# Parts of the output normalisation moved from VectorE to ScalarE and GpSimd in an RWKV layer, with a new order of steps

**Trace summary.** The page is one execution under the profiler, slowest core; times in us unless marked ns, Lnnn a source line. Parts: engine busy times, 40 slices in busy tenths (PEclk is TensorE's granted clock), DMA queues, the critical chain, the costliest instruction groups (busy, mean ns, idle before and its releaser), DMA issues.

```text
span 226.1 us, 3460 instructions; the slowest of 8 cores (222.3 to 226.1 us)
## 1 busy us (share of the span) xinstructions
PE 201.4 (89%) x1118; PEld 129.1 (57%) x1118; DVE 171.1 (76%) x291; ACT 107.1 (47%) x291; POOL 131.6 (58%) x133
## 2 busy tenths in 40 slices
PE   7598899939995988998898779899999989999994
PEld 2354777815663656766666247367754644847753
DVE  0745424999999999999899889999999911766014
ACT  2220471554373155776554549567866462154420
POOL 0407618265957799993979646985979924301000
PEclk9799996985997999999997999999999999999999
DMA  5999109962388478424852497978840100001002
GB/s 142 275 325 334 77 12 244 258 146 62 74 203 272 111 186 222 115 63 104 179 122 69 103 254 198 235 134 239 226 103 2 46 0 4 0 0 49 0 0 93
DMA packets 9954, 29.86 MB, mean 132 GB/s; under 512 B 1904, under 2 KB 3568, under 8 KB 8912
## 3 DMA queue, kind: packets, MB, share of 16 engines
q1 hardware_dynamic: 9072, 25.08, 44.0%
q10 hardware_dynamic: 864, 4.56, 6.0%
HBM read 10.69 MB, written 1.05 MB: 52 GB/s over the span
## 4 chain that ended last, share of the span: by engine, by line
PE 58%; DVE 14%; issue 8%; DMA 7%; ACT 6%; POOL 6%; SPq 1%; ACTq 0%; POOLq 0%; DVEq 0%
PE ps_a L431 20%; DVE state L925 8%; PE ps_k L431 5%; PE ps_d L494 5%; PE ps_a L598 5%; PE ps_d L431 5%; PE ps_y L542 4%; DMA state<-v_late 3%; DMA c_first<-in_first 3%; PE ps_d L587 3%; POOL state L1085 2%; DVE state L912 2%; PE ps_a L468 2%; PE ps_a L525 2%; PE ps_f L551 1%
## 5 line engine op out<-in xcount | busy, mean ns | idle before, releaser
L1085 POOL TENSOR_TENSOR state<-state,pr 128x1024 f32<-128x1024 f32 x32 | 69.5, 2179 | 14.6 <-DVE state L925 9.7
L925 DVE TENSOR_TENSOR_SCAN state<-ps_k,c_later,state 128x256 f32<-128x256 f32 x64 | 42.6, 730 | 0.0
L925 DVE TENSOR_TENSOR_SCAN state<-ps_k,carried,state 128x256 f32<-128x256 f32 x64 | 42.3, 727 | 0.0
L912 DVE TENSOR_TENSOR state<-state,ps_k 128x1024 f32<-128x1024 f32 x32 | 38.1, 1206 | 4.8 <-ACT ps_k L736 3.6
L542 PE MATMUL ps_y<-state,c_later 128*32 128x256 f32 x256 | 20.1, 404 | 2.5 <-POOL state L1085 2.0
L431 PE MATMUL ps_k<-mixed_k,W_Wk 128*128 128x256 f32 x64 | 18.7, 447 | 0.0
L431 PE MATMUL ps_a<-mixed_r,W_Wr 128*128 128x256 f32 x64 | 18.0, 431 | 0.0
L431 PEld LDWEIGHTS ps_k<-mixed_k,W_Wk 128*128 128x128 f32 x64 | 13.9, 223 | 3.4 <-issue 1.1
L431 PE MATMUL ps_a<-mixed_v,W_Wv 128*128 128x256 f32 x64 | 15.2, 387 | 0.7 <-POOL mixed_v L1066 0.7
L431 PEld LDWEIGHTS ps_a<-mixed_r,W_Wr 128*128 128x128 f32 x64 | 13.4, 217 | 3.8 <-issue 1.5
L431 PEld LDWEIGHTS ps_a<-channel,W_fWk 128*128 128x128 f32 x128 | 14.8, 192 | 1.4 <-issue 1.4
(11 more groups left out here) (118 smaller groups left out, 344.2 us busy)
## 6 DMA issues: line engine op xcount, KB each, us to landing
state<-v_first SPq DMA_DIRECT2D x16, 514.0 KB, 5.7
state<-v_late SPq DMA_DIRECT2D x16, 514.0 KB, 4.6
W_Wv<-in_Wv ACTq DMA_DIRECT2D x1, 1024.0 KB, 11.4
...
```

What stands on the lines that cost most here:

```text
L912: nc.vector.tensor_tensor(four, four, ps_k[par][:, 0:N].unsqueeze(1).to_broadcast([P, Q, N]), ALU.mult)\
L925: nc.vector.tensor_tensor_scan(column, ps_k[par][:, N:2 * N], column, (s0, carried)[b][:, g, i, q:q + 1], ALU.mult, ALU.add)\
L1085: nc.gpsimd.tensor_tensor(before(n), before(n), pr[:, s % 2, :].unsqueeze(1).to_broadcast([P, Q, N]), ALU.mult).then_inc(rs_set, 1)
```

**Timings so far.**

| what | value |
|---|---|
| measured times | lowest 227.94 us, median 228.6 us |
| profiled execution | 227.86 us |
| its span on the slowest core | 226.1 us (eight cores 222.3 to 226.1 us) |
| busy over the span | PE 201.4, DVE 171.1, POOL 131.6, ACT 107.1 us |
| busy in 60 to 180 us, the sum of six stretches of 20 us | DVE 116.7, PE 108.7, POOL 95.1, ACT 70.1 us |
| first scan on VectorE | 40.8 us |
| idle of VectorE at the product with v rows and at the normalisation (0 to 226 us) | 0.4 and 6.8 us, the latter 6.2 us once |

**Reference program.**

```python
sx = shifted(xa) - xa                       # xa = layer norm of x
xv = xa + sx * (maa_v + mv)                 # the same for w, k, r, g
w = exp(-exp(time_decay + tanh(xw @ decay_w1) @ decay_w2))
r, k, v = xr @ Wr.T, xk @ Wk.T, xv @ Wv.T   # per head of 16
g = silu(xg @ Wg.T)

def step(s, inp):                           # scan over 512 positions
    k_l, v_l, w_l, r_l = inp
    a = k_l[..., :, None] * v_l[..., None, :]
    out = einsum('bhs,bhst->bht', r_l, faaaa * a + s)
    return a + w_l[..., None] * s, out

y = ((y - gm) * rsqrt(gv + EPS)) * gn_w + gn_b   # per head of 16
x = x + y * g @ Wo.T
xc = layer norm of x                        # then the channel mix:
x = x + sigmoid(xr2 @ fWr.T) * (square(relu(xk2 @ fWk.T)) @ fWv.T)
```

**Change tried.** For the groups 0 to 6, the product of the head sums with v is no longer one VectorE instruction but a ScalarE copy out of PSUM and a GpSimd multiply, and the normalisation likewise: a ScalarE copy that scales by `gn_w`, then a GpSimd multiply (a new step, `scaled`). Group 7 keeps both on VectorE. In the second half, the v mix is split as those of r and g already are: ScalarE adds the offset, GpSimd multiplies by `sx`. The order of all steps is a new one, of which the first lines, the piece around group 4's normalisation and the end are shown.

```diff
@@ -43,13 +43,15 @@
 KINDS = ("w", "k", "v", "r", "g")
 
 VECTOR_TURNS = (2, 3)
-MIX_BY_ACT = ((1, "r"), (1, "g"))
+MIX_BY_ACT = ((1, "v"), (1, "r"), (1, "g"))
 NORM_BY_ACT = {1: (2, 3), 2: (0, 1)}
 SHIFT_BY_POOL = {1: (0, 2, 3), 2: (0, 1)}
 BLEND_BY_ACT = (0, 1)
 LOW_BY_ACT = (1,)
 READ_BY_DVE = ()
 SUM_BY_ACT = range(GROUPS)
+VALUE_BY_POOL = range(GROUPS - 1)
+SPREAD_BY_POOL = range(GROUPS - 1)
 VECS = ("ln1_w", "ln1_b", "ln2_w", "ln2_b", "maa_x", "maa_w", "maa_k", "maa_v", "maa_r", "maa_g",
         "time_decay", "faaaa", "gn_w", "gn_b", "fmaa_k", "fmaa_r")
 EARLY = 4
@@ -66,83 +68,81 @@
...
-        ("stats", 1, 0), ("warm", 4), ("fetch", 0, 0, 0), ("fetch", 0, 0, 1), ("stats", 1, 1), ("norm", 1, 0),
-        ("norm", 1, 1), ("turn", 1, 0), ("shift", 1, 0), ("turn", 1, 1), ("shift", 1, 1), ("fetch", 0, 0, 2),
...
-        ("reduce", 5, 0), ("spread", 4), ("shift", 2, 0), ("stats", 2, 1), ("reduce", 5, 1), ("reduce", 5, 2),
-        ("project", 1, 1, "g"), ("reduce", 5, 3), ("gated", 4), ("first", 1, 2, 1), ("blend", "fmaa_r", 0),
-        ("read", 1, 2, 0), ("kv", 1, 2, 1), ("sum_y", 5), ("head_sums", 5), ("rows", 5, 1), ("project", 1, 2, "r"),
...
-        ("reduce", 7, 2), ("head_sums", 7), ("sum_y", 7), ("reduce", 7, 3), ("warm", 4), ("centre", 7),
-        ("variance", 7), ("out", 2, (0, 1, 2)), ("spread", 7), ("out", 3, (0, 1, 2)), ("blend", "fmaa_k", 1),
-        ("gated", 7), ("out", 2, (3,)), ("stats", 2, 2), ("fetch", 1, 3, 0), ("out", 3, (3,)), ("key", 1),
-        ("turn", 2, 2), ("stats", 2, 3), ("rows", 7, 0), ("norm", 2, 2), ("norm", 2, 3), ("fetch", 1, 3, 1),
-        ("rows", 7, 1), ("shift", 2, 2), ("fetch", 1, 3, 2), ("turn", 2, 3), ("blend", "fmaa_k", 2),
-        ("blend", "fmaa_r", 2), ("value", 1), ("receptance", 2), ("shift", 2, 3), ("key", 2), ("key", 3),
-        ("receptance", 3), ("blend", "fmaa_r", 3), ("blend", "fmaa_k", 3), ("fetch", 1, 3, 3), ("value", 2),
-        ("value", 3),
+        ("fetch", 0, 0, 0), ("warm", 1), ("fetch", 0, 0, 1), ("stats", 1, 0), ("fetch", 0, 0, 2), ("stats", 1, 1),
+        ("warm", 4), ("warm", 2), ("norm", 1, 0), ("norm", 1, 1), ("turn", 1, 0), ("turn", 1, 1), ("shift", 1, 0),
...
+        ("reduce", 5, 1), ("load", 2), ("out", 1, (0, 1, 2, 3)), ("first", 1, 1, 3), ("spread", 4), ("norm", 2, 0),
+        ("slot", 1, 2, 0), ("fade", 1, 2), ("rows", 5, 0), ("scaled", 4), ("read", 1, 1, 3), ("turn", 2, 0),
+        ("first", 1, 2, 0), ("gated", 4), ("kv", 1, 2, 1), ("project", 1, 1, "g"), ("head_sums", 5), ("shift", 2, 0),
...
+        ("receptance", 1), ("reduce", 7, 2), ("reduce", 7, 3), ("fetch", 1, 3, 0), ("sum_y", 7), ("head_sums", 7),
+        ("centre", 7), ("warm", 4), ("variance", 7), ("out", 2, (0, 1, 2)), ("spread", 7), ("gated", 7),
+        ("out", 3, (0, 1, 2)), ("out", 2, (3,)), ("stats", 2, 2), ("out", 3, (3,)), ("stats", 2, 3), ("load", 3),
+        ("norm", 2, 2), ("key", 1), ("norm", 2, 3), ("turn", 2, 2), ("shift", 2, 2), ("rows", 6, 1), ("turn", 2, 3),
+        ("fetch", 1, 3, 1), ("rows", 7, 0), ("blend", "fmaa_k", 2), ("fetch", 1, 3, 2), ("blend", "fmaa_r", 2),
+        ("value", 1), ("shift", 2, 3), ("key", 2), ("scaled", 7), ("receptance", 2), ("receptance", 3),
+        ("blend", "fmaa_r", 3), ("blend", "fmaa_k", 3), ("key", 3), ("value", 2), ("value", 3), ("fetch", 1, 3, 3),
+        ("rows", 7, 1),
@@ -274,7 +274,7 @@
 
         diag_set, diag_full, dv_set, y_set, cen_full, yc_set, sq_set, var_full = map(
             sem, ("diag_set", "diag_full", "dv_set", "y_set", "cen_full", "yc_set", "sq_set", "var_full"))
-        first_rs_set, newton_set = map(sem, ("first_rs_set", "newton_set"))
+        first_rs_set, newton_set, sums_set, spread_set = map(sem, ("first_rs_set", "newton_set", "sums_set", "spread_set"))
         hvar_set, hrs_set, rep_set, rs_full, yn_set, z_set, yg_set = map(
             sem, ("hvar_set", "hrs_set", "rep_set", "rs_full", "yn_set", "z_set", "yg_set"))
 
@@ -749,6 +749,12 @@
                 act.wait_ge(scan_set, Q * n + Q)
                 nc.scalar.activation(carried[:, g, i, :], columns(n)[:, :, N], ACT.Copy).then_inc(carry_set, 1)
 
+            def head_sums(s):
+                if s not in VALUE_BY_POOL:
+                    return
+                act.wait_ge(diag_full, s + 1)
+                nc.scalar.activation(diag[:, :], ps_f[:, 0:N], ACT.Copy).then_inc(sums_set, 1)
+
             def sum_y(s):
                 if s not in SUM_BY_ACT:
                     return
@@ -776,6 +782,12 @@
                     nc.scalar.activation(fin_s[:, P * t:P * t + P].rearrange("p (a h e) -> p a h e", a=HG, h=HG),
                                          head_rs[:, t, :].unsqueeze(1).unsqueeze(3).to_broadcast([P, HG, HG, 2]), ACT.Copy)\
                         .then_inc(rep_set, 1)
+
+            def scaled(s):
+                if s not in SPREAD_BY_POOL:
+                    return
+                act.wait_ge(rs_full, s + 1)
+                nc.scalar.activation(fin_s[:, :], ps_f[:, 0:N], ACT.Copy, scale=half_gn[:, 0, s % G:s % G + 1]).then_inc(spread_set, 1)
 
             def gated(s):
                 if s == GROUPS - 1:
@@ -806,9 +818,9 @@
                 act.dma_start(W[n][:, :, :], dram[n]).then_inc(big_in[n], 16)
             act.wait_ge(small_in["first"], 16)
             steps = {"turn": turn, "norm": norm, "shift_scaled": shift_scaled, "low_rank": low_rank, "mix": mix, "blend": blend, "decay": decay,
-                     "project": project, "fade": fade, "first": first, "carry": carry, "sum_y": sum_y, "centre": centre,
+                     "project": project, "fade": fade, "first": first, "carry": carry, "head_sums": head_sums, "sum_y": sum_y, "centre": centre,
                      "variance": variance,
-                     "spread": spread, "gated": gated, "receptance": receptance,
+                     "spread": spread, "scaled": scaled, "gated": gated, "receptance": receptance,
                      "key": key}
             for stage, *at in order:
                 if stage in steps:
@@ -934,6 +946,8 @@
                                                ALU.mult, ALU.mult).then_inc(diag_set, 1)
 
             def head_sums(s):
+                if s in VALUE_BY_POOL:
+                    return
                 dve.wait_ge(diag_full, s + 1)
                 dve.wait_ge(v_rows_in[s % 2], 16 * 2 * Q * (s // 2 + 1))
                 nc.vector.tensor_tensor(diag[:, :], ps_f[:, 0:N], v_rows[:, s % 2, :], ALU.mult).then_inc(dv_set, 1)
@@ -947,6 +961,8 @@
                 nc.vector.tensor_tensor(fin_y[:, :], ps_y[:, 0:N], diag[:, :], ALU.add).then_inc(y_set, 1)
 
             def spread(s):
+                if s in SPREAD_BY_POOL:
+                    return
                 dve.wait_ge(rs_full, s + 1)
                 dve.wait_ge(sq_set, s + 1)
                 g = s % G
@@ -1085,6 +1101,13 @@
                 nc.gpsimd.tensor_tensor(before(n), before(n),
                                         pr[:, s % 2, :].unsqueeze(1).to_broadcast([P, Q, N]), ALU.mult).then_inc(rs_set, 1)
 
+            def head_sums(s):
+                if s not in VALUE_BY_POOL:
+                    return
+                pool.wait_ge(sums_set, s + 1)
+                pool.wait_ge(v_rows_in[s % 2], 16 * 2 * Q * (s // 2 + 1))
+                nc.gpsimd.tensor_tensor(diag[:, :], diag[:, :], v_rows[:, s % 2, :], ALU.mult).then_inc(dv_set, 1)
+
             def variance(s):
                 pool.wait_ge(hvar_set, s + 1)
                 pool.wait_ge(first_rs_set, s + 1)
@@ -1096,6 +1119,12 @@
                 pool.wait_ge(newton_set, 3 * s + 3)
                 nc.gpsimd.tensor_tensor(head_rs[:, :, :], head_rs[:, :, :], newton[:, :, :], ALU.mult).then_inc(hrs_set, 1)
 
+            def scaled(s):
+                if s not in SPREAD_BY_POOL:
+                    return
+                pool.wait_ge(spread_set, s + 1)
+                nc.gpsimd.tensor_tensor(fin_y[:, :], fin_y[:, :], fin_s[:, :], ALU.mult).then_inc(yn_set, 1)
+
             def gated(s):
                 if s == GROUPS - 1:
                     return
@@ -1110,8 +1139,8 @@
                     nc.gpsimd.tensor_tensor(x_all[:, n, :], x_all[:, n, :], rr[:, n % 2, :], ALU.add).then_inc(sum_set, 1)
 
             pool.wait_ge(consts_set, 3)
-            steps = {"stats": stats, "shift": shift, "low_rank": low_rank, "mix": mix, "blend": blend, "read": read, "variance": variance,
-                     "gated": gated, "value": value}
+            steps = {"stats": stats, "shift": shift, "low_rank": low_rank, "mix": mix, "blend": blend, "read": read, "head_sums": head_sums,
+                     "variance": variance, "scaled": scaled, "gated": gated, "value": value}
             for stage, *at in order:
                 if stage == "turn" and at == [1, 0]:
                     pool.wait_ge(small_in["first"], 16)
```

(75 more changed lines are left out.)

12 lines of the change are left out of this document (2 added, 10 removed).

**Outcome.** Run time went up by 4.2%.

The changed kernel took 237.87 us (median of four runs, 237.12 to 238.45) against 228.27 us before: ratio 1.042, 95% interval 1.037 to 1.047. It is slower by 4.2%, outside the forecast range of 220.0 to 228.8 us. One of the four runs of before took 256.28 us, and the granted clock of that launch is not known; without it the median of before would be 227.94 us, 0.33 us lower.

The account below looks back on a forecast made before the run. The prediction took VectorE to bound the kernel between the first scan and the last: 8.1 us removed, less about 4 us of new waits, takes it from about 228.3 to 224.2 us, range 220.0 to 228.8 us.

Parts of the forecast that it names:

- VectorE bounds the stretch of the scans, and 8.1 us come off it: Between first and last scan VectorE is busy 116.7 of 120 us (60 to 180 us); work removed there saves 8.1 us.
- the eighteen instructions: Taken off VectorE: seven v products (2.9 us), seven normalisations (3.3 us), four v mixes (1.9 us), 8.1 us in all.
- Half of the 8.1 us goes to new waits: New order hides only half the gain; handovers between ScalarE and GpSimd and fuller engines cost about 4 us of waits.
- The time of about 224 us: Whole kernel: 8.1 us less about 4 us of new waits, from about 228.3 to 224.2 us.
- three engines at 96 to 97%: In the 60 to 180 us stretch, shortened to 112 us, VectorE, GpSimd (107.8 us) and TensorE (108.7 us) nearly full.
- The named way to the slow side: GpSimd sets the pace where mixes, finalisation and reads meet; late buffers delay VectorE over 8.1 us: 230 us; slower by over 2%: 0.09.
- its 12 us: GpSimd's added multiplies: seven twice at about 729 ns (10.2 us), two at about 1,266 ns (2.5 us), 12.7 us in all.
- 376 ns was forecast: ScalarE gains fourteen copies at 376 ns and four offsets, about 7 us, with room for them.

**Why the prediction was wrong.**

**The main cause.** The change as timed is slower because the granted clock of TensorE on pairs of cores falls from 1.00 to 0.81 about 44 us after the start and stays there until about 203 us, but for a stretch at 0.50 between 61 and 75 us. In six launches such cores, called limited here, took 235.2 us (median) and the others, called free, 217.6 us, so the limit costs 17.6 us, and as it met at least one pair in each of ten launches it set the time in every one. With a wait of TensorE put between two projections just before 44 us (0.15 to 0.56 us on the sixteen cores traced), 1 pair of 40 was limited instead of 24 of 40. On the chip that ran both it was none of 16 against 8 of 16, and the kernel took 221.02 us where the one without the wait took 239.28 us. A wait of 2 us placed 8 us later left 12 of 24 pairs limited.

**VectorE bounds the stretch of the scans, and 8.1 us come off it: right in kind, somewhat too large.** On free cores the changed kernel's VectorE is busy 164.1 to 164.4 us against 170.8 to 171.3 us before, 6.9 us less. The mean durations of the eighteen instructions do sum to 8.1 us, but neighbouring instructions overlap in the trace (64 scans of 730 ns make 46.7 us and are busy for 42.6 us), so their sum is more than the engine gets back. Free cores end 7 us earlier (217.6 against 224.4 us, medians). The clean comparison is that of the kernel with the early wait against the kernel before on one chip, both without limited pairs: 221.07 against 227.71 us, 6.6 us or about 3% less.

**Half of the 8.1 us goes to new waits: mis-sized.** The forecast took 4 us; with 6.9 us off VectorE and 6.6 us off the time, 0.3 us is left. The two handovers of each finalisation between ScalarE and GpSimd were hidden nearly in full, and here the order counts: the same assignment in the old order, with the new step placed in the one way that was tried, had its free cores at 247.5 to 256.9 us, with 16.2 us in which VectorE waited for the finalisation of the group before. The new order with the old assignment had them at 230.6 to 236.7 us. Neither half of the change gains alone.

**The time of about 224 us: the step that failed is the unspoken one, that the matmuls of the new order would run at the clock of before.** The forecast added up TensorE's work, 108.7 us from 60 to 180 us, as a fixed amount, and foresaw three engines at 96 to 97%. It had no term for the clock. At 0.81 TensorE was busy 290 ns for each matmul of 256 columns against 238 ns at 1.00, and 563 against 459 ns for each of 512 columns, 22% more. It then was busy 123.4 of 125 us and became the bound in VectorE's place. Without the limit two errors partly offset each other, 1.2 us too much taken off VectorE and 3.7 us too much added for waits, and with a base 0.6 us lower on that chip the time came out 3 us under the likeliest.

**The named way to the slow side: not what happened.** It was GpSimd setting the pace, with 230 us. GpSimd did get its 12 us (143.5 us busy against 131.6), the seven value products took 738 ns each and the seven normalisations 733 ns, as forecast from a 729 ns row, and with all of that in place the kernel with the early wait is faster than before. ScalarE's scaling copies took 473 ns where 376 ns was forecast, and it had room for them.

**What the verdict rests on.** The kernel before has limited pairs too, in 14 of the 29 launches whose clocks are known; twelve of these took 240.5 to 245.8 us and two 250.1 and 255.2 us. On one chip all its seven launches were limited, and there it took 241.11 us and the changed kernel 239.28 us. The 4.2% is thus the difference between a kernel that is limited in each launch and one that, by its times near 228 us, was not in the launches compared. With no pair limited the new order and assignment, the early wait included, are worth about 3% to the good. What the change did besides is make the limit likelier: 24 of 40 pairs in ten of ten launches, instead of 16 of 116. On the one chip that ran both it is 8 of 16 against 8 of 28 pairs, which alone would not settle it.

**How far the cause is shown.** That the clock fell, when, and what it cost is read from the traces of the changed kernel. For the kernel before only the mean clocks of its limited cores are known; 0.81 is inferred there. That what TensorE does ahead of 44 us matters is shown by the early wait, and borne out by a kernel in which a small w projection was moved between the two r projections without any wait (2 of 16). It isn't shown what the limit answers to. It is not the amount of idle time: in the kernel with the early wait, the wait of 0.57 us that the changed kernel has right behind these projections shrinks to 0.2 us or nothing, and on half of its cores the new one is only 0.15 or 0.16 us. What is common to the two kernels with few limited pairs is that the 16 matmuls of the two r projections no longer run as one block of 3.72 us. But free cores of the changed kernel run the same block in the same launch, so it does not bring the limit on by itself. The kernel before has 2.54 us of idle TensorE shortly after that place and 9 us at 1.2 GHz behind it, which fits. With the old assignment in the new order the same early wait left 4 of 24 pairs limited, against 5 of 16 without (on two chips), so other places can bring it on as well, and no trace caught one of them. That the load of VectorE, GpSimd and the transfers, which all run at that moment, takes part was not tried; the wait also shifts TensorE's work against theirs.

The Trainium skill, page "TensorE: Matmul & The Clock Gate", part 1, "Seeing it yourself", tells of a peak-current limiter that takes the whole die to 13/16 of the clock (81.2%) once a third core of it runs dense matmuls, and holds it while the load lasts, as a third state beside 1.2 and 2.4 GHz. The 0.81 of the rows agrees with it in height. Its lasting agrees in part: it holds for about 159 us here, but is gone at about 203 us while TensorE is busy the whole time from 196 to 206 us. Its reach does not agree: cores 0 and 1 stood at 0.81 while 2 and 3 of the same die kept 1.00, and in 15 launches of the kernel before and of the one with the early wait it was one pair or two that had a mean clock under 0.90, so by these measurements it acts by pairs of cores.
